# Eight cores, layer norm of the attention output: the mean for seven of eight tiles summed by VectorE, the scaling moved to GpSimd

## The chip, the cores and the metric

The kernel runs on all eight cores of one Trainium2 chip. Each core computes 4096 rows of the input, independently of the others. The metric is the device time in microseconds of the slowest core. Engines are named as the profile names them: PE is TensorE, DVE is VectorE, ACT is ScalarE, POOL is GpSimd, SP is SyncE.

## The reference, cut to what matters

```python
# x: 8 x 4096 x 1024 f32, one 4096 x 1024 slice per core; 16 heads of 64
def attn(query):                       # query = layernorm(x)
    q = relu(heads(query @ Wq + bq));  k = relu(heads(query @ Wk + bk))
    v = heads(query @ Wv + bv);        u = query @ Wu + bu
    kv  = abs_clamp(einsum('bhnd,bhne->bhde', k, v))
    out = einsum('bhnd,bhde->bhne', q, kv)          # back to n x 1024
    mu, var = mean(out, -1), var(out, -1)
    out = (out - mu) * rsqrt(var + EPS) * ln_w + ln_b
    return (u * out) @ Wo + bo
x = x + attn(layernorm(x))
x = x + ffn(layernorm(x))              # 1024 -> 4096, gelu, -> 1024, with low-rank terms
```

The change touches only the mean `mu` of `out` and the line with `rsqrt`.

## The kernel before

Each core works on `NT` = 8 tiles (t = 0 to 7) of `T` = 512 rows. Everything is written out by hand, one instruction stream per engine, with semaphores between them: there is no scheduler, and the order in the source is the order on each engine. A first stage computes the first layer norm and the matrix kv of all heads (up to about 262 us in the profile). The attention stage follows (262 to 630 us), one iteration per tile, then the feed-forward part.

The attention works with the 1024 columns on partitions: eight chunks (j or c = 0 to 7) of 128 columns x 512 rows. In iteration t PE does, in this order: the q projection of tile t+1 in eight groups of eight matmuls (`proj`, L397; in t = 7 eight groups of the feed-forward part stand there, L549); the u projection of tile t in eight groups, with the product q times kv of tile t+1 (`attn`, L517) between them from the third on, and `mean2(t+1)` (L526) behind the second; the output projection of tile t in eight groups (L699); last `stats2(t+1)`, two matmuls (L538, L539) that sum the squares over partitions. The groups take the PSUM banks 4 to 7 in turn (`turn`), so each waits until the group four places before it was evicted.

- The mean. `mean2(t)` adds up eight matmuls of the q chunks with `mk`, the row sums of kv divided by 1024, into bank 0; all 128 partitions then hold the mean of each row. ACT copies it to `mu2` (L892).
- Centering. `center` (DVE, L1249) subtracts `mu2` from the attention product and writes `xc2`. ACT squares it (L904); POOL adds the squares up in `acc` (L1716) and splits the sum into two bf16 parts, `s_hi` and `s_lo` (`split`, L1703, L1705); `stats2` sums those over partitions. ACT makes the inverse deviation `rs2` (`rstd2`, L914, L916).
- Scaling. `scaled` (DVE, L1258) computes `xc2 * ln_w * rs2` into eight tiles `z`; ACT adds `ln_b` (`shift_z`, L908); `gate` (DVE, L1267) multiplies by u and writes `prod`, which the output projection reads.
- `residual` (DVE, L1276, L1052) adds the output projection to `xr`, in which POOL has added the bias bo before (`add_bo`, L1699, four instructions of 128x1024).
- The second layer norm of tile t-1: ACT `rstd3` (L923, L926), DVE `shift3` (L1292, a small 128x4 instruction, the first of an iteration on DVE), ACT `norm3` (L932). On ACT the four `norm3` stand between the evictions of q: `evict_q(t+1, 0)`, `evict_q(t+1, 1)` (L871), `norm3(t-1, 0)`, `evict_q(t+1, 2)`, and so on.
- `fold_piece` (DVE, L1301) adds a low-rank term to the first feed-forward weights; 32 of them run in iterations 3, 4, 5 and 7 between the scaling and the gates, 8 between the gates of iteration 7. POOL issues the loads of these weights and of the second ones (L1728 to L1746, L1692).

## Time and profile before

| | us |
|---|---|
| median of 3 runs | 1430.24 |
| lowest, highest | 1426.58, 1432.5 |
| the profiled execution | 1427.01 |
| its span on the slowest core (core 7) | 1425.5 |
| spans of the eight cores | 1412.5 to 1425.5 |

The profile shows one execution on core 7, with its own time of 1427.01 us, 1.5 us above the span and 3.2 us under the median. Its page gives the busy time of every engine, a chain of what released what, and groups of instructions; the trace behind it answers questions on single stretches. A record of a matmul lasts 379 ns because matmuls are pipelined; their starts are some 216 ns apart. In the timeline, neighbouring records of one line are merged: "x4" is four instructions, and the time is that from the first start to the last end.

### The profile page before, as it was taken

The page shows a single profiled execution, that of the slowest core. Times are in us where ns is not written, and L with a number is a line of the kernel's source. Part 1 is how long each engine was busy: PE and PEld are TensorE (multiplying, and loading weights), DVE is VectorE, ACT ScalarE, POOL GpSimd, SP SyncE. Part 2 cuts the span into 40 slices and gives each one's busy share as a digit, 9 for nine tenths or more (in the row PEclk, how much of TensorE's full clock was granted, in tenths as well). Part 3 has the DMA queues.
Part 4 walks back from the last instruction along what each step waited for, and adds up shares of the span by engine and source line. Part 5 has one row for each costly group of instructions (what it writes and reads, how often), then busy time and mean ns, then how long its engine had stood idle before and what let it go on. Part 6 is the DMA issues. An engine that isn't in the chain of part 4 may idle for free.

```text
span 1425.5 us, 23707 instructions; the slowest of 8 cores (1412.5 to 1425.5 us)
## 1 busy us (share of the span) xinstructions
PE 1397.0 (98%) x7918; PEld 769.3 (54%) x7918; DVE 1052.0 (74%) x1578; ACT 572.6 (40%) x1029; POOL 276.5 (19%) x226
## 2 busy tenths in 40 slices
PE   7998999999999999999999999999999999999998
PEld 4443444444444444444444477377485584774863
DVE  5756794286688776876963988778797787887884
ACT  3666400545754355524024046065073280460640
POOL 0534600252345434500110000000000001000000
PEclk9999999999999999999999999999999999999999
DMA  8669854736994356478887762843925818619444
GB/s 257 210 170 244 192 112 89 192 67 175 232 217 108 119 178 176 113 160 166 150 286 235 203 211 70 249 185 119 280 104 171 281 52 257 245 63 280 162 148 177
DMA packets 140293, 253.25 MB, mean 178 GB/s; under 512 B 95376, under 2 KB 95376, under 8 KB 125584
## 3 DMA queue, kind: packets, MB, share of 16 engines
q1 hardware_dynamic: 125952, 184.63, 43.8%
q0 software_dynamic: 12112, 58.73, 17.3%
q10 hardware_dynamic: 2112, 8.39, 1.9%
q8 instruction: 67, 1.10, 0.3%
q14 instruction: 50, 0.41, 0.1%
HBM read 190.91 MB, written 62.91 MB: 178 GB/s over the span
## 4 chain that ended last, share of the span: by engine, by line
PE 89%; DMA 7%; DVE 2%; issue 1%; SPq 1%; ACT 0%; DVEq 0%; POOL 0%; ACTq 0%; POOLq 0%
PE psum L617 23%; PE psum L721 21%; PE psum L397 15%; PE psum L699 7%; PE psum L549 5%; PE psum L485 5%; PE psum L440 5%; PE psum L566 4%; DMA w<-w1t 2%; PE psum L459 2%; DMA w<-w2p_d 1%; DMA w<-w2t 1%; PE psum L526 1%; PE psum L517 1%; DMA ln<-lns 1%
## 5 line engine op out<-in xcount | busy, mean ns | idle before, releaser
L617 PE MATMUL psum<-w,hs 128*128 128x512 bf16 x1120 | 243.8, 379 | 4.6 <-DMA w<-w2p_d 4.4
L1030 ACT ACTIVATE h_sb<-x_sb,cf 128x256 bf16<-128x256 f32 x384 | 174.4, 503 | 59.7 <-DVE x_sb L1489 22.9
L1019 ACT COPY x_sb<-psum 128x512 f32<-128x512 f32 x144 | 78.5, 575 | 290.6 <-PE psum L721 290.6
L617 PEld LDWEIGHTS psum<-w,hs 128*128 128x128 bf16 x1120 | 109.2, 98 | 138.2 <-issue 7.4
L1409 DVE TENSOR_TENSOR hs<-h_sb 128x2048 bf16<-128x2048 bf16 x70 | 84.3, 1221 | 61.6 <-PE psum L617 41.8
L397 PE MATMUL psum<-ln,wu_sb 128*128 128x512 bf16 x512 | 118.7, 379 | 1.0 <-DVE prod L1267 1.0
L699 PE MATMUL psum<-wo_sb,prod 128*128 128x512 bf16 x512 | 114.1, 379 | 0.0
L397 PE MATMUL psum<-ln,wq_sb 128*128 128x512 bf16 x512 | 113.1, 379 | 0.0
L549 PE MATMUL psum<-l3c,w 128*128 128x512 bf16 x512 | 111.2, 379 | 0.8 <-DVE w L1301 0.8
L1423 DVE TENSOR_TENSOR x_sb<-psum,x_sb 128x512 f32<-128x512 f32 x140 | 90.3, 685 | 27.8 <-PE psum L617 25.3
L440 PE MATMUL psum<-wk_sb,ln 128*128 128x512 bf16 x448 | 99.7, 384 | 4.5 <-DMA ln<-lns 4.5
L721 PE MATMUL psum<-xs,w 128*128 128x256 bf16 x768 | 99.5, 273 | 0.0
L617 PE MATMUL psum<-w,h_sb 128*128 128x512 bf16 x448 | 97.8, 379 | 0.0
L950 ACT ACTIVATE h_sb<-psum,cf 128x512 bf16<-128x512 f32 x64 | 43.9, 689 | 131.2 <-PE psum L549 130.9
L721 PE MATMUL psum<-l3c,w 128*128 128x256 bf16 x768 | 91.7, 273 | 0.0
L721 PE MATMUL psum<-l3c,tr 128*128 128x256 bf16 x768 | 91.7, 273 | 0.0
L1267 DVE SCALAR_TENSOR_TENSOR prod<-psum,cf,z 128x512 bf16<-128x512 f32 x64 | 47.8, 750 | 59.3 <-PE psum L397 57.7
L1770 POOL DMA_DIRECT2D out<-x_sb x31 | 22.2, 716 | 353.7 <-DVE x_sb L1423 278.7
L549 PEld LDWEIGHTS psum<-l3c,w 128*128 128x128 bf16 x512 | 50.1, 98 | 61.5 <-issue 1.3
L397 PEld LDWEIGHTS psum<-ln,wu_sb 128*128 128x128 bf16 x512 | 50.0, 98 | 61.6 <-issue 1.5
L699 PEld LDWEIGHTS psum<-wo_sb,prod 128*128 128x128 bf16 x512 | 50.1, 98 | 60.4 <-issue 0.3
L397 PEld LDWEIGHTS psum<-ln,wq_sb 128*128 128x128 bf16 x512 | 49.9, 98 | 58.7
(149 smaller groups left out, 2192.3 us busy)
## 6 DMA issues: line engine op xcount, KB each, us to landing
w<-w2p_d SPq DMA_DIRECT2D x78, 1024.0 KB, 9.5
x_sb<-x_d POOLq DMA_DIRECT2D x32, 512.0 KB, 8.1
out<-x_sb POOLq DMA_DIRECT2D x31, 512.0 KB, 8.6
ln_d<-lns SPq DMA_DIRECT2D x8, 1024.0 KB, 8.7
xa<-x ACTq DMA_DIRECT2D x4, 2048.0 KB, 9.7
xr<-x SPq DMA_DIRECT2D x4, 2048.0 KB, 10.6
x_sb<-x SPq DMA_DIRECT2D x4, 2048.0 KB, 13.9
w<-w1t POOLq DMA_DIRECT2D x8, 1024.0 KB, 11.4
```

Of the source, the lines that this page charges most:

```text
L397: mm = e.matmul(out, w[:, k * D + j * 128:k * D + (j + 1) * 128], ch(src, k), start=(k == 0), stop=(k == 7), skip_group_check=True)
L440: mm = e.matmul(bank(2 + (n + hf) % 4), ln1[t % 2][:, k * T + u * 128:k * T + (u + 1) * 128], wk_sb[:, k * D + hf * 512:k * D + (hf + 1) * ...
L485: mm = e.matmul(gbank(p, i), x_part(m)[:, k, i * 128:(i + 1) * 128], k_part(m)[:, k, :], start=(k == 0 and m not in (6, 7)), stop=(k == 11 ...
L549: mm = e.matmul(b, chunk1(jc // 4, jc % 4, k), ch(l3c, k), start=(k == 0), stop=(k == 7), skip_group_check=True)
L566: mm = e.matmul(bank(2 * u + nh), h_sb[:, jc * T + u * 128:jc * T + (u + 1) * 128], w2_sb[s][:, kk * 512:(kk + 1) * 512], start=(n < 2 and ...
L617: mm = e.matmul(bank(2 * (i % 2) + 1 - v), a, unit(t, pos)[:, kk * 512:(kk + 1) * 512], start=(kc == 0), stop=(kc == 15), skip_group_check ...
L699: mm = e.matmul(b, prod[:, k * T + u * 128:k * T + (u + 1) * 128], wo_sb[:, k * D + hf * 512:k * D + (hf + 1) * 512], start=(k == 0), stop ...
L721: mm = e.matmul(out[:, q * 256:(q + 1) * 256], lhs(q, k), rhs(k), start=(first and q == 0 and k == 0), stop=(last and k == 3), skip_group_ ...
L1019: e.copy(scratch(d, i), src).then_inc(a_c, 1)
L1030: e.activation(h_sb[:, c * T + 256 * th:c * T + 256 * th + 256], scratch(d, i)[:, q * 256:(q + 1) * 256], AF.Gelu, bias=b1s[:, c:c + 1]).t ...
L1409: op(out, x, y).then_inc(v_hs, 1)
L1423: op(y, bank(2 * (i % 2) + 1 - v), y).then_inc(v_y, 1)
```

## The change

For t = 1 to 7 the mean is no longer the product of eight matmuls. DVE sums the chunks of q, each multiplied by the f32 row sums `mkf`, into a new f32 tile `macc` (`weighted`, eight instructions, each after the eviction of its chunk), and `mean_split` makes the bf16 parts `s_hi` and `s_lo` of it; `mean2` is then two matmuls of these with the constant 1/1024. Tile 0 keeps its eight matmuls. `scaled` goes from DVE to POOL as a plain product of `xc2` and `rs2`, at the head of the iteration's work there, before `add_bo`; the weight `ln_w` becomes the scale of ACT's `shift_z`. The semaphore `v_z2` becomes `g_z2`; POOL's `split` now waits for `mean2` of its tile, since both use `s_hi` and `s_lo`. The folds stand between the instructions of `weighted` and the gates. On POOL the load of `w1[4]` is now issued before the last scaling and the last `add_bo`.

```diff
@@ pe
             if t:
                 e.wait_ge(a_m2, t)
-            e.wait_ge(a_q, 8 * t + 8)
+                e.wait_ge(v_mn, 10 * t)
+                e.matmul(bank(0), jm[:], s_hi[:], start=True, stop=False, skip_group_check=True)
+                e.matmul(bank(0), jm[:], s_lo[:], start=False, stop=True,
+                         skip_group_check=True).then_inc(p_m2, 1)
+                return
+            e.wait_ge(a_q, 8)
@@ act
         def shift_z(t, c):
-            e.wait_ge(v_z2, 8 * t + c + 1)
-            e.activation(zb[c][:], zb[c][:], AF.Identity, bias=lnbs[:, c:c + 1]).then_inc(a_zb, 1)
+            e.wait_ge(g_z2, 8 * t + c + 1)
+            e.activation(zb[c][:], zb[c][:], AF.Identity, bias=lnbs[:, c:c + 1],
+                         scale=lnws[:, c:c + 1]).then_inc(a_zb, 1)
@@ dve
-        def scaled(t, c):
...
-            e.scalar_tensor_tensor(zb[c][:], ch(xc2, c), lnws[:, c:c + 1], rs2[:],
-                                   ALU.mult, ALU.mult).then_inc(v_z2, 1)
+        def weighted(t, j):
+
+            n = 10 * (t - 1)
+            e.wait_ge(a_q, 8 * t + j + 1)
+            if n + j:
+                e.wait_ge(v_mn, n + j)
+            if j == 0:
+                e.wait_ge(v_kvc, 4)
+                e.tensor_scalar_mul(macc[:], ch(q_sb, 0), mkf[:, 0:1]).then_inc(v_mn, 1)
+            else:
+                e.scalar_tensor_tensor(macc[:], ch(q_sb, j), mkf[:, j:j + 1], macc[:],
+                                       ALU.mult, ALU.add).then_inc(v_mn, 1)
+
+        def mean_split(t):
+
+            n = 10 * (t - 1)
+            if t > 1:
+                e.wait_ge(p_s2, t + 7)
+            e.wait_ge(v_mn, n + 8)
+            e.tensor_copy(s_hi[:], macc[:]).then_inc(v_mn, 1)
+            e.wait_ge(v_mn, n + 9)
+            e.tensor_sub(s_lo[:], macc[:], s_hi[:]).then_inc(v_mn, 1)
...
         for t in range(NT):
             if t:
                 shift3(t - 1)
-            fold = {4: 1, 5: 2, 7: 3}.get(t)
-            if fold is not None:
-                for k in range(4):
-                    fold_piece(fold, k)
-            for c in range(8):
-                scaled(t, c)
+            fold = {3: 0, 4: 1, 5: 2, 7: 3}.get(t)
...
+            for j in range(8):
+                if t < 7:
+                    weighted(t + 1, j)
+                if fold is not None and (j < 4 or t == 7):
+                    fold_piece(fold, j)
+            if t < 7:
+                mean_split(t + 1)
             for c in range(8):
                 gate(t, c)
                 if t < 7 and c >= 2:
                     center(t + 1, c - 2)
                 if t == 7:
                     fold_piece(4, c)
+                elif fold is not None and c < 4:
+                    fold_piece(fold, c + 4)
@@ pool
+        def scaled(t, c):
+            if c == 0:
+                e.wait_ge(a_r2, 2 * t + 2)
+                if t:
+                    e.wait_ge(v_pr, 8 * t)
+                    e.wait_ge(p_o, 8 * t)
+            e.wait_ge(v_at, 8 * t + c + 1)
+            e.tensor_mul(zb[c][:], ch(xc2, c), rs2[:]).then_inc(g_z2, 1)
...
-            if t > 1:
-                e.wait_ge(p_s2, t + 7)
+            e.wait_ge(p_m2, t + 1)
             split(n + 8)
...
         for t in range(1, NT):
+            for c in range(8):
+                scaled(t - 1, c)
             if t > 1:
                 add_bo(t - 1)
...
-        add_bo(7)
         e.wait_ge(d_w1[3], 16)
         e.dma_start(out=w1_sb[4][:], in_=w1_d[4]).then_inc(d_w1[4], 16)
+        for c in range(8):
+            scaled(7, c)
+        add_bo(7)
```

How the instructions stand on two engines shows what the words do not. DVE before, at the head of iteration 2 (the brackets name the semaphores waited for; `a_r3` is the inverse deviation of the second norm, `a_r2` that of this one):

```order
L1292 SCALAR_TENSOR_TENSOR nbt<-mv,rst 128x4 [waits a_r3,a_a3]
L1258 SCALAR_TENSOR_TENSOR z_84<-xc_79,cf,rs_124 128x512 [waits a_r2,v_pr,p_o,v_at]
L1258 SCALAR_TENSOR_TENSOR z_85<-xc_79,cf,rs_124 128x512 [waits v_at]
...
L1258 SCALAR_TENSOR_TENSOR z_91<-xc_79,cf,rs_124 128x512 [waits v_at]
L1267 SCALAR_TENSOR_TENSOR prod<-psum,cf,z_84 128x512 [waits p_u,a_zb]
```

DVE of the changed kernel, the same place (`a_q` counts q chunks that ACT has evicted, `v_mn` DVE's own steps of the mean):

```order
L1314 SCALAR_TENSOR_TENSOR nbt<-mv,rst 128x4 [waits a_r3,a_a3]
L1268 TENSOR_SCALAR macc<-q_sb,mkf 128x512 [waits a_q,v_mn,v_kvc]
L1270 SCALAR_TENSOR_TENSOR macc<-q_sb,mkf,macc 128x512 [waits a_q,v_mn] x7
L1279 CAST s_hi<-macc 128x512 [waits p_s2,v_mn]
L1281 TENSOR_TENSOR s_lo<-macc,s_hi 128x512 [waits v_mn]
L1289 SCALAR_TENSOR_TENSOR prod<-psum,cf,z_85 128x512 [waits p_u,a_zb]
```

Where eight scalings stood between `shift3` and the gates, now stand ten instructions of the mean, each behind an eviction of q or behind the one before it.

POOL before, from the end of one iteration's squares to the next one's:

```order
L1705 TENSOR_TENSOR s_lo<-acc,s_hi 128x512 [waits g_st]
L1699 TENSOR_TENSOR xr_74<-xr_74,bo_b 128x1024 [waits d_xr0]
L1699 TENSOR_TENSOR xr_74<-xr_74,bo_b 128x1024 x3
L1714 CAST acc<-sq_0_75 128x512 [waits a_s2,g_st]
L1716 TENSOR_TENSOR acc<-acc,sq_1_76 128x512 [waits a_s2,g_st]
```

POOL of the changed kernel, the same place one iteration on (the eight z are L1729, of which the first, second and last are shown):

```order
L1735 TENSOR_TENSOR s_lo<-acc,s_hi 128x512 [waits g_st]
L1762 DMA w_2_45<-w1t 128x4096
L1729 TENSOR_TENSOR z_85<-xc_79,rs_125 128x512 [waits a_r2,v_pr,p_o,v_at]
L1729 TENSOR_TENSOR z_86<-xc_79,rs_125 128x512 [waits v_at]
...
L1729 TENSOR_TENSOR z_92<-xc_79,rs_125 128x512 [waits v_at]
L1720 TENSOR_TENSOR x_sb<-x_sb,bo_b 128x1024 [waits d_xr1]
L1720 TENSOR_TENSOR x_sb<-x_sb,bo_b 128x1024 x3
L1744 CAST acc<-sq_0_75 128x512 [waits a_s2,g_st]
```

The four `add_bo` instructions, which began as soon as the squares were split, now stand behind the eight products, whose first waits for `rs2`.

## Rows read from the trace of the kernel before

**Rows 1.** Page, first part: busy time, share of the span, instructions.

```profile
PE 1397.0 (98%) x7918; PEld 769.3 (54%) x7918; DVE 1052.0 (74%) x1578; ACT 572.6 (40%) x1029; POOL 276.5 (19%) x226
```

**Rows 2.** Windows (busy us and instructions, clock, DMA share, GB/s), 316 to 588.

```profile
316.00:588.00 272.00, 272.00 (x1262) 123.33 (x1261) 198.52 (x296) 139.80 (x206) 120.55 (x88) 1.00 0.62 162
```

**Rows 3.** Timeline (start us, us, what, idle before), PE, iteration 2.

```profile
361.30 0.38 PE L538 MATMUL psum<-s_hi,jm 128*128 128x512 bf16 x1
...
361.74 13.98 PE L397 MATMUL psum<-ln,wq_sb 128*128 128x512 bf16 x64
375.55 3.62 PE L397 MATMUL psum<-ln,wu_sb 128*128 128x512 bf16 x16
379.00 1.89 PE L526 MATMUL psum<-q_sb,mk 128*128 128x512 bf16 x8
380.73 1.89 PE L397 MATMUL psum<-ln,wu_sb 128*128 128x512 bf16 x8
...
406.63 0.38 PE L538 MATMUL psum<-s_hi,jm 128*128 128x512 bf16 x1
```

**Rows 4.** Timeline, ACT, iteration 2.

```profile
362.83 0.63 ACT L916 ACTIVATE rs<-rs 128x512 f32<-128x512 f32 x1
...
367.96 1.24 ACT L932 ACTIVATE lnb<-x_sb,nbt,rst 128x1024 bf16<-128x1024 f32 x1 [1.76 <-DVE nbt L1292]
369.11 0.67 ACT L871 ACTIVATE q_sb<-psum,cf 128x512 bf16<-128x512 f32 x1
...
375.87 0.69 ACT L871 ACTIVATE q_sb<-psum,cf 128x512 bf16<-128x512 f32 x1 [0.38 <-PE psum L397]
```

**Rows 5.** Timeline, DVE, heads of iterations 2 and 6.

```profile
364.43 3.38 DVE L1292 SCALAR_TENSOR_TENSOR nbt<-mv,rst 128x4 f32<-128x4 f32 x1 [0.98 <-ACT rst L926]
367.73 5.38 DVE L1258 SCALAR_TENSOR_TENSOR z<-xc,cf,rs 128x512 f32<-128x512 bf16 x8
...
545.73 0.22 DVE L1292 SCALAR_TENSOR_TENSOR nbt<-mv,rst 128x4 f32<-128x4 f32 x1 [0.98 <-ACT rst L926]
546.04 7.39 DVE L1258 SCALAR_TENSOR_TENSOR z<-xc,cf,rs 128x512 f32<-128x512 bf16 x8
```

**Rows 6.** Timeline, POOL, the bias additions of iterations 2 and 6.

```profile
358.51 9.27 POOL L1699 TENSOR_TENSOR xr<-xr,bo_b 128x1024 f32<-128x1024 f32 x4
...
538.94 9.30 POOL L1699 TENSOR_TENSOR xr<-xr,bo_b 128x1024 f32<-128x1024 f32 x4
```

**Rows 7.** Line L1292 (duration ns min/median/max, first and last start, forms).

```profile
L1292 DVE SCALAR_TENSOR_TENSOR nbt<-mv,rst x8: 164/218/3382, 318.9 to 636.3; 128x4 f32<-128x4 f32 x8
```

**Rows 8.** Timeline, DVE and POOL at 173 us, and line L1671.

```profile
173.24 3.49 DVE L1121 TENSOR_TENSOR pq<-keys 128x512 bf16<-128x512 bf16 x2 [0.46 <-ACT keys L798]
...
173.28 2.38 POOL L1671 TENSOR_TENSOR ks<-ks,keys 128x1024 f32<-128x1024 f32 x1 [1.32 <-ACT keys L798]
...
L1671 POOL TENSOR_TENSOR ks<-ks,keys x31: 2123/2129/2377, 49.0 to 173.3; 128x1024 f32<-128x1024 f32 x31
```

**Rows 9.** Groups by form, POOL, 200 to 650 us (busy us, mean ns | idle).

```profile
L1716 POOL TENSOR_TENSOR acc<-acc,sq 128x512 f32<-128x512 f32 x49 | 56.7, 1156 | 48.9 <-ACT sq L904 48.8
```

**Rows 10.** Timeline, iteration 0: POOL, ACT, PE.

```profile
275.15 9.27 POOL L1699 TENSOR_TENSOR xr<-xr,bo_b 128x1024 f32<-128x1024 f32 x4 [22.45 <-DMA xr<-x]
...
285.01 0.63 ACT L916 ACTIVATE rs<-rs 128x512 f32<-128x512 f32 x1
...
287.18 1.89 PE L526 MATMUL psum<-q_sb,mk 128*128 128x512 bf16 x8
...
292.02 1.89 PE L397 MATMUL psum<-ln,wu_sb 128*128 128x512 bf16 x8 [1.02 <-DVE prod L1267]
```

**Rows 11.** PE's timeline and windows behind idle stretches before the attention.

```profile
125.84 8.54 PE L440 MATMUL psum<-wk_sb,ln 128*128 128x512 bf16 x31 [2.36 <-DMA ln<-lns]
...
126.00:129.50 3.50, 3.50 (x10) 1.25 (x9) 0.18 (x1) 0.93 (x1) 2.12 (x1) 0.51 1.01 173
...
20.00:23.70 3.70, 3.70 (x19) 2.43 (x19) 1.69 (x5) 1.79 (x3) 0.00 (x0) 0.50 1.00 335
```

**Rows 12.** Timeline, iteration 7 and after: PE, POOL, PE.

```profile
587.93 0.38 PE L538 MATMUL psum<-s_hi,jm 128*128 128x512 bf16 x1
...
606.08 0.53 POOL L1692 DMA_DIRECT2D w<-w2t  x1 [12.03 <-PE psum L397]
...
665.33 7.07 PE L549 MATMUL psum<-l3c,w 128*128 128x512 bf16 x32 [0.84 <-DVE w L1301]
```

More of the change, by code:

```diff
@@ L135, in build_nc @@
     s_hi, s_lo = at("s_hi", T, BF16, HO + 18 * KB), at("s_lo", T, BF16, HO + 19 * KB)
+    macc = at("macc", T, F32, HO + 20 * KB)
     bo_b = at("bo_b", 1024, F32, HO + 28 * KB)
@@ L363, in build_nc @@
         sem(n) for n in ("p_q", "a_q", "p_at", "v_at", "p_u", "p_o", "v_x1", "g_xb")]
-    p_m2, a_m2, a_s2, p_s2, g_st, a_r2, v_z2, a_zb, v_pr = [
-        sem(n) for n in ("p_m2", "a_m2", "a_s2", "p_s2", "g_st", "a_r2", "v_z2", "a_zb", "v_pr")]
+    p_m2, a_m2, a_s2, p_s2, g_st, a_r2, g_z2, a_zb, v_pr = [
+        sem(n) for n in ("p_m2", "a_m2", "a_s2", "p_s2", "g_st", "a_r2", "g_z2", "a_zb", "v_pr")]
+    v_mn = sem("v_mn")
     v_b3, v_m3, a_r3, v_n3, a_a3 = [sem(n) for n in ("v_b3", "v_m3", "a_r3", "v_n3", "a_a3")]
@@ L912, in rstd2 @@
             if t:
-                e.wait_ge(v_z2, 8 * t)
+                e.wait_ge(g_z2, 8 * t)
             e.activation(rs2[:], bank(1), AF.Ln, bias=eps_c).then_inc(a_r2, 1)
@@ L940, in evict_h @@
                 if jc == 8:
-                    e.wait_ge(v_z2, 64)
+                    e.wait_ge(g_z2, 64)
                 if jc == 16:
@@ L1247, in center @@
                 if t:
-                    e.wait_ge(v_z2, 8 * t)
+                    e.wait_ge(g_z2, 8 * t)
             e.tensor_sub(ch(xc2, j), bank(bank_of[("at", t, j)]), mu2[:]).then_inc(v_at, 1)
-        def scaled(t, c):
-            if c == 0:
-                e.wait_ge(a_r2, 2 * t + 2)
-                if t:
-                    e.wait_ge(v_pr, 8 * t)
-                    e.wait_ge(p_o, 8 * t)
-            e.wait_ge(v_at, 8 * t + c + 1)
-            e.scalar_tensor_tensor(zb[c][:], ch(xc2, c), lnws[:, c:c + 1], rs2[:],
-                                   ALU.mult, ALU.mult).then_inc(v_z2, 1)
+        def weighted(t, j):
[17 more added lines that the diff above has]
+            e.tensor_sub(s_lo[:], macc[:], s_hi[:]).then_inc(v_mn, 1)
         def gate(t, c):
@@ L1320, in dve @@
                               chunks(l3c)[:, :, 2:17:2]).then_inc(v_odd, 1)
-                for k in range(8):
-                    fold_piece(0, k)
-            if fold is not None:
-                for k in range(4, 8):
-                    fold_piece(fold, k)
+            for j in range(8):
[5 more added lines that the diff above has]
+                mean_split(t + 1)
             for c in range(8):
@@ L1600, in sp @@
                 e.dma_start(out=rows_sb(xr[t % 2]), in_=rows(x_d[t + 2])).then_inc(d_xr[t % 2], 16)
-        e.wait_ge(v_z2, 64)
+        e.wait_ge(g_z2, 64)
         e.dma_start(out=b2b[:], in_=bc_d[:, 3072:4096]).then_inc(d_b2, 16)
```

## The prediction

> **What bounds the kernel now.** I read the page's busy times first, then the windows of the attention stage, then the timeline of one iteration, engine by engine. PE is busy 98% of the span [rows 1], and from 316 to 588 us it is busy all of the time at the full clock [rows 2]: six iterations of 45.33 us each, from one `stats2` to the next [rows 3]. In this stage every matmul removed is time gained, if nothing on another engine becomes late; and every wait put into PE's stream is time lost in full. All other engines have room on average: DVE is busy 198.5 of 272 us, POOL 120.6 [rows 2]. What decides is when they are busy, so below I count from T, the start of `stats2(t)` (361.30 us in iteration 2).
>
> **What the change takes from PE.** A `mean2` of eight matmuls takes 1.73 us (379.00 to 380.73) [rows 3], 0.216 us a matmul; two remain, so 6 x 0.216 = 1.3 us are saved in each of seven tiles, 9.1 us in all. The scaling's 5.4 us of DVE [rows 5] and ACT's multiply by a scale in an instruction that it issues anyway are off PE's path: nothing.
>
> **When the mean is due.** PE reaches `mean2(t+1)` at T+17.7 (379.00 - 361.30) and begins the third u group, U, at T+19.4 [rows 3]. Before, the mean needed only ACT's last eviction of q. Now that eviction ends at T+15.3 (375.87 + 0.69) [rows 4], then the last `weighted` follows (0.74 us; I take the form of `scaled`, 5.38 us for eight with overlap [rows 5]), a cast (between 0.2 and 0.6, I take 0.45) and a subtraction (0.74), with some 0.1 us to start each: T+17.5. So even undisturbed it is in time by only 0.2 us.
>
> **What it meets.** The trace shows a conflict between these two engines. In iteration 2 DVE starts the tiny `shift3` at 364.43, and it takes 3.38 us [rows 5] where the median is 0.22 and the minimum 0.16 [rows 7]: it ends at 367.81, and POOL's four `add_bo` end at 367.78 (358.51 + 9.27) [rows 6]. In iteration 6 the same happens to the first `scaled`: the eight take 7.39 us instead of 5.38 and POOL ends at 548.24 [rows 5, 6]. Both are DVE instructions with two inputs in SBUF while POOL works on SBUF. `weighted`, the subtraction of the split and the folds have this form; gates, `center` and `residual` read one input from PSUM.
>
> Who gets in at a change of instruction? The four `add_bo` are 2.31 us apart, so at 364.43 the third was running, and it ended near 365.5; DVE was not let in there but only after the fourth. The other way round POOL was: at 173.28 it asked 0.04 us after DVE's 128x512 had begun, took 2.38 instead of 2.13 us, hence waited 0.25, and the next DVE instruction, already queued, stood behind it [rows 8]. So I take it that a waiting DVE instruction is passed by POOL's next as long as POOL's follow without a gap, while POOL needs only one DVE instruction to end. The first one is a single boundary, though repeated in iterations 1 and 3 and on all the cores; 545.73 [rows 5] is an arrival just at a boundary, which slipped through in 0.22 us.
>
> **How long POOL's run is.** Before it began ahead of T and ended at T+6.5. Now its first product waits for `rs2`, ready at T+2.2 (362.83 + 0.63) [rows 4], with some 0.3 us to react: T+2.5. A 128x512 instruction takes 1.16 us [rows 9], 1.12 without the overlap; bounds for the product, which the trace does not show: 1.0 (half a 128x1024 of 2.13 [rows 8]) to 1.3. Eight make 8.9; then the four `add_bo`, whose waits are long met, 9.3. The run goes from T+2.5 to T+20.6, without a gap.
>
> **Iterations 1 to 6.** `shift3` comes at T+3.1 (364.43 - 361.30), 0.6 us into the first product, and stands until T+20.6. Behind it on DVE stand all of `weighted`. On ACT, `norm3(t-1, 0)` waits for it, and behind that stand the evictions of q from the third on: `norm3` begins at T+20.8, the third eviction ends 1.82 us later (367.96 to 369.78 [rows 4]), T+22.6. PE has done six q groups by T+10.8 (0.44 + 6 x 1.73) and waits for that bank until T+22.65. Four groups remain before `mean2`, 6.9 us: T+29.6 at the full clock. But PE was idle for 11.9 us. After 2.36 us of idleness the trace shows the clock at 0.51, near 1.2 of 2.4 GHz, for 3.5 us of work, and after an early pause at 0.50 up to 23.7 us, 5.6 us behind the restart [rows 11]: 1.75 to 2.8 us of work lost, I take 2.25. That makes T+31.8. The mean is ready at T+31.4: four `norm3` of 1.24 and six evictions of 0.67 us, less their overlap, end some 8 us after T+20.8, then the last `weighted` and the split follow as above, with 0.4 us for slower q groups; PE's own lateness covers it. With two matmuls, U is T+32.25 instead of T+19.4: **+12.8 us** in each of six iterations, the saving of 1.3 included; 76.9 us. From U on all is as before, z having been ready since T+11.5; the squares start with U too.
>
> **Iteration 0.** No `shift3` here. `rs2` is ready at 285.64 [rows 10], when DVE is at the third or fourth `weighted` (it could start only after POOL's 284.42). POOL gets in near 286.6 and keeps DVE out for 9.0 us, to 295.6; five instructions and the split take 5.2 more, 300.8. PE reaches `mean2(1)` at 287.18 and does U at 301.3 instead of 288.9 (287.18 + 1.73): 12.4, plus 2.25 for the clock, less the 1.02 it waited for a gate [rows 10]: 13.6 us.
>
> **Iteration 7.** No mean here, but the same `shift3`, `norm3` and eight groups whose banks ACT evicts: the third u group goes from T+17.7 to T+31.8, 14.1 us. Here the loads of the weights hang on POOL as well: the first second-layer load came at T+18.2 (606.08 - 587.93) [rows 12] and now stands behind `add_bo(7)`, T+20.7. PE being 14 us later, this is hidden, and so is the 0.84 us that PE waited for the last fold [rows 12]: 13.3 us.
>
> **The sum.** 76.9 + 13.6 + 13.3 = 103.8 us on the profiled execution's 1427.0: 1530.8. That one stands 3.2 under the median of the runs, so the forecast is **1534**. The unknown prices give 1515 to 1550: the product 1.0 to 1.3 us (-8 to +10), the clock 1.75 to 2.8 (-4 to +4), and whether an arrival slips through.
>
> **A rule that says less.** By the Trainium skill's "SBUF — State Buffer", "Who interferes with whom", a DVE instruction with two SBUF inputs contends with GpSimd's reads, and whoever issues first has the shared pair for the whole instruction. On the first half the trace agrees (3.38 for 0.22 us [rows 5, 7]). On the second it would let DVE in after each of POOL's instructions, and the sum would be that of rival one.
>
> **Rival one: DVE gets in after one POOL instruction, or two.** For it speaks that only one lost boundary is in the record; against it that it was lost at all, in three iterations. `shift3` ends at T+3.8, so q flows as before; each later DVE instruction waits for one POOL instruction. Some six fit among the products. Then the last `weighted`, the cast and the subtraction each wait for an `add_bo` of 2.3 us: the mean comes at T+26.9 and U at T+27.3, +7.9, and +2.25 for the clock after 9 us of idleness: 10.1 x 6 = 61. Iteration 0 costs about 12, iteration 7 about 7 (POOL's run, stretched by eight folds of 0.66, delays the weight loads by 7.9). Together 80: **1510**. With two instructions each it is a few us more.
>
> **Rival two: `shift3` slips through**, as at 545.73, if POOL's first product starts later than I think (after T+3.1) or ends just then. Then q flows and only the mean waits: eight `weighted` from T+20.6 at 0.76, the split, T+28, U T+28.4; +9.0 and 2.25, times six, 68, with 13.6 and about 9 for the others: **1520**. This lies in the forecast's own range.
>
> **Rival three, the other side: the conflict does not reach the mean.** If `weighted` with its small scalar operand, or products each with a wait of its own, let both engines run, the mean comes at T+17.5, before the 17.7 at which PE asks. Then 9.1 us are gained, less the 2.6 by which the weight loads come later against T and PE's 0.84 us wait for a fold grows: 1430.2 - 6.5 = **1424**. The point from which it turns is small: 0.2 us of slack, and 1.3 us more of lateness an iteration cancel the gain. Against it: `scaled`, the same form with f32 and bf16 operands, did wait [rows 5].
>
> **Chances.** The forecast with rival two 0.64, rival one 0.22, the conflict only in part (1430 to 1485) 0.06, rival three 0.05, worse than 1556 0.03. A range from 1480 to 1556 holds a little over 8 in 10. Rival three's gain of 6.5 us is just under 0.5% (7 us, about what a measurement of this kernel can tell from no change), so its chance is split: faster 0.03, within 0.5% 0.04, slower 0.93.
>
> **What would show it.** Right: DVE's 128x4 instruction lasts about 17 us in iterations 1 to 7 and ends with POOL's last `add_bo`; `norm3`'s first instance starts at T+20.8; PE is idle twelve us before its seventh q group; the granted clock drops behind each; iterations last 58 us. By rival one the 128x4 lasts under 2 us and single `weighted` instructions 2 to 3 us each, between POOL's. By rival three PE's `mean2` has no idle time before it. What would make me wrong beyond these: POOL pausing between its products, which opens a gap for DVE at each, or the clock not falling.

## The result and the profile after

The changed kernel takes **1501.0 us** (median of four runs; undisturbed ones 1499.3 to 1501.5), the kernel before 1429.85 (a fourth run is added to the three in the table above). The ratio is 1.049, with a 95% interval of 1.047 to 1.052. One execution took 1739.75 us with the four cores of one die at a clock of 0.81 to 0.82; it is in the median but not in the ratio. The profiled execution took 1500.5 us; its slowest core is core 2.

The page of the changed kernel, first part:

```profile
PE 1407.8 (94%) x7876; PEld 769.5 (51%) x7876; DVE 1128.6 (75%) x1584; ACT 577.4 (39%) x1029; POOL 379.7 (25%) x290
```

PE runs 42 matmuls fewer than in [rows 1], and its share fell from 98 to 94%. What it waits for, core 2 (us in total, times, longest):

```profile
PE psum L528 <- DVE s_lo L1281: 57.7, 7, 11.0
PE psum L557 <- DVE w L1323: 8.6, 3, 4.1
```

The first row is new: the mean, in each of seven iterations, for 57.7 us together. The second is the wait for folds in iteration 7 and after, 0.84 us before [rows 12]. Iteration 2 on core 2 starts at T = 378.62. Its timelines, DVE, POOL and PE:

```profile
381.74 0.55 DVE L1314 SCALAR_TENSOR_TENSOR nbt<-mv,rst 128x4 f32<-128x4 f32 x1 [0.98 <-ACT rst L935]
382.43 1.25 DVE L1268 TENSOR_SCALAR macc<-q_sb,mkf 128x512 f32<-128x512 bf16 x1
383.78 1.47 DVE L1270 SCALAR_TENSOR_TENSOR macc<-q_sb,mkf,macc 128x512 f32<-128x512 bf16 x1
...
392.59 5.58 DVE L1270 SCALAR_TENSOR_TENSOR macc<-q_sb,mkf,macc 128x512 f32<-128x512 bf16 x2 [1.06 <-ACT q_sb L879]
398.27 2.38 DVE L1279 CAST s_hi<-macc 128x512 bf16<-128x512 f32 x1
400.75 2.64 DVE L1281 TENSOR_TENSOR s_lo<-macc,s_hi 128x512 bf16<-128x512 f32 x1
...
374.93 0.59 POOL L1762 DMA_DIRECT2D w<-w1t  x1
381.11 11.44 POOL L1729 TENSOR_TENSOR z<-xc,rs 128x512 f32<-128x512 bf16 x8 [5.60 <-ACT rs L925]
392.51 10.33 POOL L1720 TENSOR_TENSOR xr<-xr,bo_b 128x1024 f32<-128x1024 f32 x4
...
403.54 0.59 PE L528 MATMUL psum<-s_hi,jm 128*128 128x512 bf16 x1 [7.05 <-DVE s_lo L1281]
403.91 0.63 PE L529 MATMUL psum<-s_lo,jm 128*128 128x512 bf16 x1
404.34 3.62 PE L400 MATMUL psum<-ln,wu_sb 128*128 128x512 bf16 x8
408.18 2.33 PE L400 MATMUL psum<-ln,wu_sb 128*128 128x512 bf16 x8
```

`shift3` asks at T+3.1 as forecast, but is let in after 0.4 us, at the end of the first product. From there the two engines take turns: each `weighted` waits for the product that is running (0.95 to 1.47 us instead of 0.75). The last two, the cast and the subtraction each wait for one `add_bo` of 2.35 us. The mean is ready at T+24.8, the third u group starts at T+25.7, and its eight matmuls take 3.62 us instead of 1.89 [rows 3]: behind 7 us of idleness the granted clock was 0.50, the lower of the two levels of 1.2 and 2.4 GHz. The window of that group on core 2 (the clock is the third figure from the end):

```profile
404.34:407.95 3.61, 3.61 (x10) 1.37 (x9) 0.37 (x1) 3.26 (x5) 0.00 (x0) 0.50 0.79 325
```

Windows of core 7, one from each `stats2` to the next (us, busy us and instructions of PE, PEld, DVE, ACT, POOL, clock, DMA share, GB/s):

```profile
328.12:379.08 50.96, 46.20 (x205) 20.38 (x204) 38.06 (x48) 22.67 (x33) 33.20 (x23) 0.93 0.62 158
379.08:433.01 53.93, 46.86 (x205) 20.58 (x204) 40.28 (x48) 30.96 (x41) 32.74 (x23) 0.91 0.75 181
433.01:488.75 55.74, 45.77 (x206) 20.27 (x204) 48.66 (x57) 22.68 (x33) 32.94 (x22) 0.91 0.42 128
...
601.34:652.26 50.92, 45.88 (x206) 20.32 (x205) 39.64 (x48) 22.68 (x33) 33.70 (x24) 0.97 0.49 132
```

Before, each lasted 45.33 us at a clock of 1.00 [rows 2, 3]. In iterations 3 to 5 four folds take turns as well, and PE waits 9.9 to 10.0 us instead of the 4.8 to 7.1 of the other three. The steps are coarse: one turn more at an `add_bo` is 2.3 us. Put together on core 7, the stages are (from its first q group to `stats2(1)`; the six iterations; the rest):

| core 7, us | start | iteration 0 | iterations 1 to 6 | rest | span |
|---|---|---|---|---|---|
| before | 245.3 | 70.7 | 271.9 | 837.5 | 1425.5 |
| after | 246.2 | 81.9 | 324.1 | 841.4 | 1493.7 |
| difference | 0.9 | 11.2 | 52.2 | 3.9 | 68.2 |

Core 7 is typical only for the six iterations, which differ by 0.4 us between the cores. Averaged over the eight cores, iteration 0 grew by 10.0 us (7.2 to 12.2) and the rest by 7.4 (834.7 to 842.0). In the rest of core 7 a wait of 4.4 us for weights of the second layer (four waits at L617 before) has gone, which hides part of its loss.

### The profile page after: what moved, and what is told of

The parts are those of the page before. It is cut to its first block, busy times and chain, and to the rows that moved or that the text cites. A ratio compares the mean times of both kernels' runs of the same rounds, so it can differ in the third digit from the quotient of the medians.

```text
span 1498.6 us, 23832 instructions; the slowest of 8 cores (1478.3 to 1498.6 us)
## 1 busy us (share of the span) xinstructions
PE 1407.8 (94%) x7876; PEld 769.5 (51%) x7876; DVE 1128.6 (75%) x1584; ACT 577.4 (39%) x1029; POOL 379.7 (25%) x290
## 4 chain that ended last, share of the span: by engine, by line
PE 82%; DVE 6%; DMA 6%; issue 2%; POOL 1%; ACT 1%; SPq 1%; DVEq 0%; ACTq 0%; POOLq 0%
PE psum L625 23%; PE psum L729 20%; PE psum L400 11%; PE psum L707 6%; PE psum L443 5%; PE psum L488 5%; PE psum L557 4%; DVE macc L1270 4%; PE psum L574 4%; DMA w<-w1t 2%; PE psum L462 2%; DMA w<-w2t 1%; DMA bk_b<-cst_bc 1%; PE psum L520 1%; DMA ln<-lns 1%
## 5 line engine op out<-in xcount | busy, mean ns | idle before, releaser
L1028 ACT COPY x_sb<-psum 128x512 f32<-128x512 f32 x144 | 78.4, 574 | 285.4 <-PE psum L729 285.4
L400 PE MATMUL psum<-ln,wu_sb 128*128 128x512 bf16 x512 | 130.3, 405 | 0.1
L557 PE MATMUL psum<-l3c,w 128*128 128x512 bf16 x512 | 115.8, 389 | 8.6 <-DVE w L1323 8.6
L1729 POOL TENSOR_TENSOR z<-xc,rs 128x512 f32<-128x512 bf16 x64 | 92.2, 1473 | 41.5 <-ACT rs L925 41.5
L1796 POOL DMA_DIRECT2D x_sb<-x_d x28 | 19.9, 713 | 305.5 <-ACT h_sb L1039 291.5
L1270 DVE SCALAR_TENSOR_TENSOR macc<-q_sb,mkf,macc 128x512 f32<-128x512 bf16 x49 | 83.1, 1696 | 10.3 <-ACT q_sb L879 7.3
L1323 DVE SCALAR_TENSOR_TENSOR w<-e_sb,oddf,w 128x512 bf16<-128x512 bf16 x64 | 72.5, 1169 | 23.4 <-DMA w<-w1t 23.4
L400 PEld LDWEIGHTS psum<-ln,wu_sb 128*128 128x128 bf16 x512 | 53.1, 104 | 70.7 <-issue 18.2
```

Of the source, the lines that this page charges most:

```text
L400: mm = e.matmul(out, w[:, k * D + j * 128:k * D + (j + 1) * 128], ch(src, k), start=(k == 0), stop=(k == 7), skip_group_check=True)
L557: mm = e.matmul(b, chunk1(jc // 4, jc % 4, k), ch(l3c, k), start=(k == 0), stop=(k == 7), skip_group_check=True)
L1028: e.copy(scratch(d, i), src).then_inc(a_c, 1)
L1270: e.scalar_tensor_tensor(macc[:], ch(q_sb, j), mkf[:, j:j + 1], macc[:], ALU.mult, ALU.add).then_inc(v_mn, 1)
L1729: e.tensor_mul(zb[c][:], ch(xc2, c), rs2[:]).then_inc(g_z2, 1)
```

## The experiments

The theory after this reading: DVE and POOL take turns, one instruction each, and the mean comes late because four or more of its instructions fall among the four `add_bo`. The rival is my forecast's: a gapless run of POOL passes DVE over. The table at the end of this section has the stages of every run.

**1. `add_bo` ahead of the products** (in the changed kernel).

```diff
         for t in range(1, NT):
-            for c in range(8):
-                scaled(t - 1, c)
             if t > 1:
                 add_bo(t - 1)
+            for c in range(8):
+                scaled(t - 1, c)
...
         e.dma_start(out=w1_sb[4][:], in_=w1_d[4]).then_inc(d_w1[4], 16)
+        add_bo(7)
         for c in range(8):
             scaled(7, c)
-        add_bo(7)
```

> The changed kernel with add_bo ahead of the eight products on POOL, as add_bo stood before; nothing is left out. Theory (each of DVE's last three steps of the mean waits for the one POOL instruction that runs, 2.3 us for add_bo and 1.16 for a product): the products now run from T+6.5 to about T+19 and meet the last steps, which wait 1 us each instead of 2.4: s_lo near T+20 instead of T+24.9 to T+27.8, PE idle 2 to 3 us an iteration, the clock hardly falls, 1435 to 1455. Rival (the whole amount of POOL's work beside DVE counts, not what stands beside the last steps): no gain against the change, about 1500.

Measured: 1479.9 us, ratio 1.037 (1.034 to 1.039), above the theory's range and below the rival's time: both missed. What neither expected is the forecast's mechanism, and here it is. Timelines of core 0, POOL, DVE and PE:

```profile
366.01 0.59 POOL L1762 DMA_DIRECT2D w<-w1t  x1
366.63 9.28 POOL L1720 TENSOR_TENSOR xr<-xr,bo_b 128x1024 f32<-128x1024 f32 x4
375.88 8.96 POOL L1729 TENSOR_TENSOR z<-xc,rs 128x512 f32<-128x512 bf16 x8
...
372.81 12.05 DVE L1314 SCALAR_TENSOR_TENSOR nbt<-mv,rst 128x4 f32<-128x4 f32 x1 [0.98 <-ACT rst L935]
...
386.97 6.27 PE L400 MATMUL psum<-ln,wq_sb 128*128 128x512 bf16 x16 [6.32 <-ACT q_sb L879]
...
472.51 9.29 POOL L1720 TENSOR_TENSOR xr<-xr,bo_b 128x1024 f32<-128x1024 f32 x4
481.75 12.33 POOL L1729 TENSOR_TENSOR z<-xc,rs 128x512 f32<-128x512 bf16 x8
```

In the run at 366.63 the 128x4 instruction was passed by nine of POOL's (the last `add_bo` and eight products) and lasted 12 us; PE ran out of banks for q, as the forecast described it. It is so in iterations 1 to 3 and 7, on all cores; in iterations 4 to 6 POOL lets DVE in (its eight products, undisturbed 8.96 us, take 12.33). So both rules hold, each in some runs of POOL. What separates them is the question of experiments 8 to 11.

**2. The products replaced by a memset.** POOL writes a constant into `z`; the scaling of the attention is left out.

```diff
-            e.tensor_mul(zb[c][:], ch(xc2, c), rs2[:]).then_inc(g_z2, 1)
+            e.memset(zb[c][:], 1.0).then_inc(g_z2, 1)
```

> The changed kernel with POOL writing a constant into the eight z tiles instead of the product, so the scaled attention output is left out of the result; same waits, same order, add_bo behind it. Theory: an instruction that reads nothing from SBUF does not hold DVE up, and it is short, so add_bo ends before T+15 and the mean is in time: PE idle under 1 us an iteration, 1422 to 1430. Rival (the lateness is in the chain of evictions, sums and split itself): PE still waits several us for s_lo and the time stays above 1470.

Measured: 1460.8 us, ratio 1.023 (1.019 to 1.026). Both expectations missed: with the products gone, `add_bo` alone still delays the mean. On the eight cores the memset itself held up none of the 220 DVE instructions with two inputs in SBUF that asked beside it; of 48 `TENSOR_SCALAR` it held 32 (0.86 us instead of 0.47 on core 2 in iteration 2). Core 2, POOL, DVE and PE:

```profile
374.15 4.06 POOL L1729 MEMSET z<- 128x512 f32 x8 [5.58 <-ACT rs L925]
378.19 10.64 POOL L1720 TENSOR_TENSOR xr<-xr,bo_b 128x1024 f32<-128x1024 f32 x4
...
378.83 12.26 DVE L1270 SCALAR_TENSOR_TENSOR macc<-q_sb,mkf,macc 128x512 f32<-128x512 bf16 x6 [1.33 <-ACT q_sb L879]
...
392.56 0.58 PE L528 MATMUL psum<-s_hi,jm 128*128 128x512 bf16 x1 [3.01 <-DVE s_lo L1281]
```

**3. `add_bo` behind the mean.** The changed kernel; POOL waits for the split before `add_bo`.

```diff
             if t > 1:
+                e.wait_ge(v_mn, 10 * t)
                 add_bo(t - 1)
```

> The changed kernel with one thing moved: GpSimd's four add_bo instructions of a tile wait for the mean's split, so that only its eight products share the time with the mean's eight instructions. In the changed kernel's trace TensorE waits 4.7 to 10.0 us for the mean in six iterations (51.7 us and the clock behind it, against before 52.2). If DVE and GpSimd take turns instruction by instruction, eight products (11.4 us from T+2.5) leave the mean done at about T+17 to T+19 in iterations without folds and T+19 to T+21 in those with four folds between: the six iterations cost -1.3 to +3 each. Iteration 0 stays as it was (+12 against before), iteration 7 too (+4): 1430 + 12 + 4 + about 5 = 1451, range 1440 to 1462. Rival, the products alone are enough to hold the mean up (DVE passed over by them, as in the run with add_bo ahead, where one 128x4 instruction lasted 12 us): the six iterations stay above +6 each and the time above 1480.

Measured: 1460.3 us, ratio 1.022 (1.020 to 1.025), within the range. With the products in turn, but no `add_bo` before the split, the mean is in time (core 7; PE's row has no idle time before it):

```profile
362.99 11.43 POOL L1729 TENSOR_TENSOR z<-xc,rs 128x512 f32<-128x512 bf16 x8 [5.59 <-ACT rs L925]
378.20 9.33 POOL L1720 TENSOR_TENSOR xr<-xr,bo_b 128x1024 f32<-128x1024 f32 x4 [3.78 <-DVE s_lo L1281]
...
378.20 0.38 PE L528 MATMUL psum<-s_hi,jm 128*128 128x512 bf16 x1
```

Iterations 1, 2 and 6 take 44.3, 45.1 and 44.9 us, shorter than before. Those with folds take 50.0: eight folds still take turns with products and with `add_bo`. One line of order is worth 40 of the six iterations' 52 us.

**4. The second tile's mean given back to PE**, and nothing else (`mean2` keeps eight matmuls for t = 1; no `weighted` in iteration 0). The expectations count tiles from one: their "tile 2" is t = 1.

> The changed kernel with the mean of tile 2 alone given back to TensorE (eight matmuls in iteration 0, as before); tiles 3 to 8 stay with DVE. By the accounting from the changed kernel's trace, iteration 0 holds 12.1 us of the 70: the time falls by 11 to 12, to 1489 (1485 to 1493), and the six iterations keep their 52. If iteration 0's loss was GpSimd's products and not the mean (DVE's turns with them), it falls by less than 6, to 1495 or above.

Measured: 1485.3 us, ratio 1.039 (1.034 to 1.044), 16 us less than the changed kernel where 11 to 12 were expected, at the edge of the range. The stages have about the size expected: on core 7 the span is 1481.9 against 1493.7, iteration 0 takes 71.4 instead of 81.9, and the six iterations stay at 324.5. The other 4 us lie in the parts outside, and no experiment took them apart: the rest differs by up to 9 us between cores (846.7 us for the rest on core 2 of the changed kernel, its slowest, 841.4 on core 7).

**5. The scaling alone** moved to POOL and ACT, the mean as before, and the folds back in their old places.

> The scaling alone is moved to POOL, at the head of its work and ahead of add_bo, with the weight on ACT; the mean stays eight matmuls on PE. Theory: POOL meets only shift3 and the folds of DVE, on which PE does not hang in iterations 1 to 6, so those stay at 45.3 us; only the weight loads behind the last add_bo come 2.6 us later, or up to 8 with the folds of iteration 7 between, so 1430 to 1437. Rival (POOL's products are late for the gates): iterations over 47 us and more than 1445.

Measured: 1433.5 us, ratio 1.006 (1.004 to 1.008), as expected. On core 7 the six iterations are 0.6 us longer and the rest 4.5 us; there folds and products stand side by side, and the loads of weights stand behind the products on POOL. That this is what the 4.5 us are was not tested.

**6. The changed kernel mended**: experiments 3 and 4 together, and folds 4 to 7 with gates 4 to 7 in place of gates 0 to 3.

> As the run with add_bo behind the split, and two more edits: tile 2's mean is TensorE's again (eight matmuls, in iteration 0), and the folds of iterations 3 to 5 that stood with gates 0 to 3 stand with gates 4 to 7, where GpSimd's add_bo is over. By turns: iteration 0 +0.5 to +2 (the scaling on GpSimd alone cost 0.5), six iterations -1.3 where the mean is ready by T+17.7 and up to +1 in those with folds, iteration 7 and the end +4 to +6: 1430 - 3 + 6 = 1433, range 1424 to 1440. Rival: the products still pass the mean, time above 1455.

Measured: 1442.9 us, ratio 1.010 (1.007 to 1.013), 3 us above the range: iterations with folds take 48.7 us where I had allowed 46.3. They take 3.5 to 4.5 us more than those without folds (44.3 to 45.1); folds and products stand side by side there.

**7. The mean alone on DVE**, the scaling on DVE as before: four of its instructions between `weighted`, four with gates 0 to 3.

> The mean alone is moved: DVE sums weighted q as in the change, but the scaling stays on DVE (its first four between the weighted sums, the others between the gates), and POOL does only what it did before, with add_bo ahead of T. Theory (the lateness comes from DVE and POOL alternating instruction by instruction on SBUF inputs, and only then): after add_bo, which ends at T+6.5, nothing of POOL meets the mean, so s_lo is ready near T+17.5, PE hardly waits (0 to 1 us in iterations 3 to 5, where folds stand between), and the 9.1 us of matmuls are gained: 1421 to 1425. Rival (summing the mean on DVE is itself too slow, whatever POOL does): PE waits for s_lo by 5 us or more in each iteration and the time is above 1450.

Measured: 1435.3 us, ratio 1.005 (1.003 to 1.006): 10 us above the range, and far below the rival's 1450. Iteration 0 was 7.7 us longer, since the mean stood behind scalings that wait for the deviation. Core 7:

```profile
288.37 0.58 PE L528 MATMUL psum<-s_hi,jm 128*128 128x512 bf16 x1 [7.92 <-DVE s_lo L1290]
```

Two of the three iterations without folds came to 44.03 us, 1.3 less than before, just what the matmuls are worth (the third to 44.3); those with folds to 46.1 to 46.9. So these places were mended: the mean of t = 1 on PE; two of the four `add_bo` wait for the mean's split; all scalings ahead of the gates; folds 4 to 7 with gates 4 to 7. The main parts of the edit, against the changed kernel (the scaling is DVE's again in it as well):

```diff
             if t > 1:
-                add_bo(t - 1)
+                add_bo(t - 1, (0, 1))
+                e.wait_ge(v_mn, 10 * t - 10)
+                add_bo(t - 1, (2, 3))
...
             for j in range(8):
-                if t < 7:
-                    weighted(t + 1, j)
+                scaled(t, j)
                 if fold is not None and (j < 4 or t == 7):
                     fold_piece(fold, j)
+                if 0 < t < 7:
+                    weighted(t + 1, j)
...
-                elif fold is not None and c < 4:
-                    fold_piece(fold, c + 4)
+                elif fold is not None and c >= 4:
+                    fold_piece(fold, c)
```

> The mean is VectorE's and the scaling too (as in the run with GpSimd's products undone), with the three costs mended that its trace shows: tile 2's mean is TensorE's again (there iteration 0 was 8 us longer, PE waiting 7.9 us for the mean behind scalings that wait for the deviation), two of the four add_bo of a tile wait for the mean's split, so that DVE starts at T+3.1 and not at T+6.2, and in iterations 3 to 5 the eight scalings all stand before the gates and four of the folds with gates 4 to 7 (there 1.4 to 2.8 us longer than the others). Sum: six iterations of 44.03 instead of 45.32 us = -7.7, iteration 0 and the end as before: 1427.4 - 7.7 = 1420, range 1416 to 1426, ratio 0.995. Rival, DVE has no room for both (nineteen instructions of 0.66 us between T+3.1 and T+17.6 leave 2 us): TensorE waits 1 to 2 us for the mean in each iteration and the time is that of before or above, 1427 to 1436.

Measured: **1422.3 us**, ratio 0.996 (0.994 to 0.998), within the range: some 0.4% faster than the kernel before, a small gain whose interval leaves out 1. Windows of core 7:

```profile
316.36:360.39 44.03, 44.03 (x206) 19.97 (x204) 34.18 (x56) 21.94 (x33) 20.03 (x16) 1.00 0.76 174
...
404.42:448.90 44.48, 44.18 (x205) 19.86 (x204) 39.22 (x65) 21.94 (x33) 19.91 (x15) 1.00 0.58 163
...
537.50:581.53 44.03, 44.03 (x205) 19.94 (x204) 34.69 (x56) 21.94 (x33) 20.74 (x16) 1.00 0.46 144
```

PE is busy without a gap at the full clock in three of the six iterations; together they take 265.2 us instead of 271.9.

**8. A wide instruction where `shift3` asks** (in experiment 1): is it the narrow 128x4 that is passed over?

```diff
...
+            if t < 6:
+                e.wait_ge(v_mn, 10 * t + 10)
+                e.scalar_tensor_tensor(macc[:], macc[:], 1.0, macc[:],
+                                       ALU.mult, ALU.add).then_inc(v_wd, 1)
             e.scalar_tensor_tensor(nbt[:], ...
```

> The run with add_bo ahead of the products, with one 128x512 instruction more (the old sum of the mean doubled in place) right ahead of shift3's 128x4 one, behind the same wait: it asks at T+3.1, where shift3 was passed over by ten GpSimd instructions and lasted 12.0 us in iterations 1 to 3. If what GpSimd is doing at that moment decides (a run of instructions that had no rival), the wide one lasts 12 to 13 us there as well. If the narrow instruction is what gets passed over, the wide one is let in at the next end of a GpSimd instruction and lasts 1.5 to 3.1 us; shift3 behind it then asks inside a run in which turns are taken: under 3 us if turns once taken stay, about 9 us if narrow ones are always passed over.

Measured, in one execution: 1480.6 us. The wide one is passed over as well, in iterations 1 to 3 on all cores, so the small size is not the cause (core 7):

```profile
382.79 12.48 DVE L1319 SCALAR_TENSOR_TENSOR macc<-macc 128x512 f32<-128x512 f32 x1 [1.05 <-ACT rst L936]
395.19 0.15 DVE L1321 SCALAR_TENSOR_TENSOR nbt<-mv,rst 128x4 f32<-128x4 f32 x1
```

**9 and 10. `shift3` asked for later**: by 1.1 us in the changed kernel (three `bn_aggr` ahead of it that write again what stands there), and by 0.6 us in experiment 1 (two of them). Does the lead over the end of POOL's instruction decide?

> The changed kernel with shift3's 128x4 instruction asked for about 0.8 us later (three bn_aggr that write again what stands there, right behind shift3's wait): at about T+3.9, early in GpSimd's second product, instead of T+3.1, 0.6 us into its first one. So far the instructions that were passed over (12.0 us in the run with add_bo ahead) asked 0.75 us or more before the end of the GpSimd instruction then running, and the ones that were let in at its end, at this place, 0.3 to 0.7 us before. If that lead decides, for the first instruction that asks in a gapless run, shift3 is passed over by products 2 to 8 and the four add_bo and lasts about 17 us, as forecast, in iterations 1 to 7: PE waits over 10 us in each and the time is 1530 to 1560. If products let DVE in and only add_bo does not, or if the ordinary case is to take turns, shift3 lasts 0.5 to 1.2 us and the time stays at 1500 to 1507.

> The run with add_bo ahead of the products, shift3's instruction asked for about 0.5 us later (two bn_aggr): at T+3.6, 0.3 to 0.7 us before the end of the third add_bo, instead of 0.75 to 0.95 us before it. If the lead decides, it is let in at the end of that add_bo in most iterations and lasts under 1 us where it lasted 12.0, PE's waits for q_sb (18.9 us in three) are gone, and the time falls from 1478 to 1440 to 1465. If it is the place (a run of add_bo that had no rival before), it is passed over again and lasts 11.5 us, and the time is about 1478.

Measured, one execution each: 1505.0 and 1479.7 us. Whoever was let in before was let in again, and whoever was passed over was passed over. In experiment 10 `shift3` asked 0.16 to 0.48 us before the end of an `add_bo` in iterations 1, 2 and 7 on core 7 (2.09 in iteration 3) and was passed over; in iterations 4 to 6 it asked 1.84 to 1.88 us before the end and was let in at that end. So the lead does not decide. Line `nbt` of the two runs, core 7, experiment 9 and then 10 (duration ns min/median/max):

```profile
L1322 DVE SCALAR_TENSOR_TENSOR nbt<-mv,rst x8: 163/732/1014, 330.1 to 708.9; 128x4 f32<-128x4 f32 x8
```

```profile
L1322 DVE SCALAR_TENSOR_TENSOR nbt<-mv,rst x8: 164/6474/11741, 329.5 to 691.6; 128x4 f32<-128x4 f32 x8
```

What was left is in POOL's rows of experiment 1: the run at 366.63, which passes DVE over, stands directly behind a DMA issue of POOL; the one at 472.51, which takes turns, does not.

**11. Three DMA issues moved** (in experiment 1): two to where POOL has nothing to do behind them, one directly ahead of a run of POOL that had none.

```diff
             for c in range(8):
                 scaled(t - 1, c)
+            if t in (2, 3):
+                e.dma_start(out=w1_sb[t - 2][:], in_=w1_d[t - 2]).then_inc(d_w1[t - 2], 16)
             ...
             square_sums(t)
-            if t < 4:
-                e.dma_start(out=w1_sb[t - 1][:], in_=w1_d[t - 1]).then_inc(d_w1[t - 1], 16)
+            if t == 4:
+                e.dma_start(out=w1_sb[2][:], in_=w1_d[2]).then_inc(d_w1[2], 16)
```

> The run with add_bo ahead of the products, GpSimd's three issues of DMAs for w1 at other places and nothing else. There, as in the kernel before, they stand directly ahead of the add_bo of iterations 1 to 3, and one more ahead of that of iteration 7: just the iterations in which the first DVE instruction to ask was passed over until GpSimd stopped (12.0 us); in iterations 4 to 6, where GpSimd issues none, it was let in at the next end. Now the first two issues stand behind the products of iterations 1 and 2, where GpSimd has nothing to do afterwards, and the third directly ahead of the add_bo of iteration 4. If a DMA issue ahead of a gapless run is what makes it pass DVE over: shift3 lasts under 1.5 us in iterations 1 to 3, about 12 us in iteration 4 and as before in 7; PE's 6 us waits for q_sb leave iterations 1 to 3 and turn up in iteration 4; the time falls from 1478 to about 1466 (1458 to 1473). If it is the iteration (its place, or no folds in it), the same three iterations hold the 12 us, iteration 4 has none, and the time is 1478 again.

Measured, core 0, POOL and DVE in iterations 1 and 4:

```profile
310.34 1.16 POOL L1735 TENSOR_TENSOR s_lo<-acc,s_hi 128x512 bf16<-128x512 f32 x1
311.46 9.28 POOL L1720 TENSOR_TENSOR x_sb<-x_sb,bo_b 128x1024 f32<-128x1024 f32 x4
320.70 12.33 POOL L1729 TENSOR_TENSOR z<-xc,rs 128x512 f32<-128x512 bf16 x8
...
318.06 0.39 DVE L1314 SCALAR_TENSOR_TENSOR nbt<-mv,rst 128x4 f32<-128x4 f32 x1 [0.80 <-ACT rst L935]
...
454.20 0.59 POOL L1764 DMA_DIRECT2D w<-w1t  x1
454.81 9.27 POOL L1720 TENSOR_TENSOR xr<-xr,bo_b 128x1024 f32<-128x1024 f32 x4
464.04 8.96 POOL L1729 TENSOR_TENSOR z<-xc,rs 128x512 f32<-128x512 bf16 x8
...
460.99 12.03 DVE L1314 SCALAR_TENSOR_TENSOR nbt<-mv,rst 128x4 f32<-128x4 f32 x1 [0.98 <-ACT rst L935]
```

The effect went where the DMA issue went: on all eight cores `shift3` lasts at most 0.40 us in iterations 1 to 3, and 12.0 to 12.1 in iteration 4. The time did not follow as expected: median 1480.5 us, ratio 1.033 (1.025 to 1.042), single runs 1462.6, 1479.8, 1481.3 and 1483.0. The range of 1458 to 1473 was missed. In the last three of these, two cores stand out at a clock of 0.966 to 0.968. In the profiled one these are cores 6 and 7; the window of iteration 5 on core 7:

```profile
528.73:582.29 53.56, 53.56 (x205) 22.19 (x204) 40.98 (x56) 23.10 (x33) 31.55 (x23) 0.81 0.42 118
```

PE has no gap there, and yet a clock of 0.81, a mixture of the two levels of 1.2 and 2.4 GHz. The other six cores end at 1445.6 to 1461.0, against 1462.4 to 1476.5 in experiment 1: some 15 us less, where 12 were expected. Why two cores did not get their clock back is open.

The stages of all runs, on core 7 (on core 0 for experiment 11):

| us | iteration 0 | iterations 1 to 6 | rest |
|---|---|---|---|
| before | 70.7 | 271.9 | 837.5 |
| after | 81.9 | 324.1 | 841.4 |
| 1 `add_bo` ahead | 77.8 | 307.4 | 840.2 |
| 2 memset | 74.9 | 297.2 | 831.1 |
| 3 `add_bo` behind the mean | 77.9 | 284.4 | 839.0 |
| 4 tile 2 back | 71.4 | 324.5 | 841.1 |
| 5 scaling alone | 71.2 | 272.5 | 842.0 |
| 6 mended | 71.2 | 280.5 | 842.5 |
| 7 mean on DVE | 78.4 | 271.4 | 832.8 |
| 7 mean on DVE, mended | 70.7 | 265.2 | 833.9 |
| 8 wide first | 81.2 | 308.9 | 843.0 |
| 9 later, after | 83.0 | 331.0 | 846.2 |
| 10 later, 1 | 81.7 | 308.1 | 844.1 |
| 11 DMA issues moved | 76.7 | 291.3 | 839.7 |

The first and the last column differ between the cores of one execution (by 5 us in iteration 0 and 9 us in the rest, in the changed kernel), so a difference of a few us there, on one core, means little.

## Why the prediction was right or wrong

The side and the range held (1501 in 1480 to 1556; slower, 0.93). The forecast of 1534 was 33 us too high, and its mechanism was not the one that acted: rival one's was, to which 0.22 had been given. That the range held is luck in part: it was made wide enough to take in rival one's 1510.

- **What bounds the kernel, and what PE saves: right.** Where the mean is in time an iteration takes 44.03 us, 1.3 less than 45.33, as worked out. The first product began at T+2.5 and took 1.15 us, inside its bounds of 1.0 to 1.3.
- **The conflict itself: right.** Its place too: the forms named (`weighted`, the subtraction, the folds) are held, and gates, `center` and `residual`, which read PSUM, never were (at most 0.03 us in 3110 cases). The one-input forms `TENSOR_SCALAR` and `CAST` are held as well (1.25 and 2.38 us in iteration 2, undisturbed 0.47 and 0.43), though they read one tile from SBUF and not two.
- **The step that failed** is "a waiting DVE instruction is passed by POOL's next as long as POOL's follow without a gap". The event it rests on (3.38 us [rows 5]) was read rightly. But all the runs of POOL in which it was seen stood directly behind a DMA issue of POOL (ahead of the one at 358.51 [rows 6], below), and the run at 538.94 [rows 6] has none ahead of it. There `shift3` asked at 545.73, 0.2 us before the third `add_bo` ended, and was let in at that end. This spoke for turns; the prediction set it aside as an arrival just at a boundary. After the change POOL waits for `rs2` between its DMA issue (374.93) and its first product (381.11), and the case is gone. The exception was taken for the rule: "repeated in iterations 1 and 3 and on all the cores" was repetition of one cause. A DMA issue of POOL is not in the page's busy time; it does stand in the timeline, directly ahead of the run, and what those iterations had in common was not looked for. POOL's timeline of the kernel before, core 7:

```profile
357.92 0.57 POOL L1731 DMA_DIRECT2D w<-w1t  x1
```

- **The other boundary** was misread as well. The row merges two DVE instructions of different sizes, 128x512 at 173.24 and 128x2048 at 173.59 [rows 8]. POOL asked at 173.28, ahead of the second and while the first ran, and got in at the first one's end. Taking turns gives the same, so the event shows no preference for POOL.
- **The terms.** Six iterations: 76.9 forecast, 61 by rival one, 52.2 measured. Iteration 0: 13.6, 12, 11.2 on core 7 and 10.0 on average over the cores. Iteration 7 and the end: 13.3, 7, 3.9 on core 7 and 7.4 on average. Here the prediction had put the wait for the last folds at nothing, as hidden; in the changed kernel PE waited 5.2 us for folds on average (2.6 to 8.6), before 1.2. Rival one's account of an iteration holds almost to the letter: six `weighted` among the products, then the last ones, the cast and the subtraction behind one `add_bo` each. It put U at T+27.3 where iteration 2 shows T+25.7. It was too high because it took every iteration to lose 7.9 us at U; PE waited 4.8 us for the mean in the first and 5.0 in the last, 9.9 to 10.0 only in the three with folds.
- **The price of the clock: right.** 2.25 us was assumed behind each gap. In iteration 2 the two groups behind it lost 2.2 (3.62 and 2.33 us instead of 1.89 each), the first at a granted clock of 0.50.
- **Rival three** (no conflict at the mean) was wrong for the change as written, but the slack of 0.2 us on which it turned was read rightly: experiment 7's mended form lives on it, with PE waiting 0 to 0.3 us.
- **The Trainium skill**, "SBUF — State Buffer", "Who interferes with whom": the shared pair goes, for one whole instruction, to whoever starts first. For runs of POOL without a DMA issue ahead, the traces agree, and I should have given its rival more than 0.22. For runs behind one the traces differ, and they decide: 12.0 us, nine instructions.

## What to carry to other kernels

Before moving work to an engine whose instructions hold up those of a busy one, lay the two instruction streams side by side over one iteration and count turns: each dependent instruction waits for one of the other's, so long instructions of the other engine (2.35 us here) must not stand beside a chain of short ones that PE waits for. Putting `add_bo` behind the mean was worth 40 us here. When one event in a trace is to be a rule, list all iterations where it does and does not occur and ask what the first have in common, engine issues that count as idle included.
